# An early-fusion block on eight cores: direction 1's preparation one block later and in one batch on VectorE, and the image zeroed earlier in the DMA queue

**Profile.** The page is one execution under the profiler, slowest core; times in us unless marked ns, Lnnn a source line. Parts: engine busy times, 40 slices in busy tenths (PEclk is TensorE's granted clock), DMA queues, the critical chain, the costliest instruction groups (busy, mean ns, idle before and its releaser), DMA issues.

```text
span 104.0 us, 2304 instructions; the slowest of 8 cores (101.1 to 104.0 us)
## 1 busy us (share of the span) xinstructions
PE 91.8 (88%) x856; PEld 66.4 (64%) x856; DVE 76.1 (73%) x110; ACT 73.8 (71%) x182; POOL 60.2 (58%) x58
## 2 busy tenths in 40 slices
PE   4998999989949999999899688888888889999790
PEld 1384984834426875775566477777776677859380
DVE  0004288799987498689999999999999943578731
ACT  4001787899999936999996999999993013966640
POOL 7700997033099968771677699999999800400000
PEclk9999999999996699999999999999999999999999
DMA  2989859102787700039389100000000000000002
GB/s 62 235 171 280 226 113 361 34 22 21 222 159 216 286 9 1 6 67 302 90 211 365 56 6 0 0 0 6 0 0 6 0 0 0 0 3 0 0 0 71
DMA packets 6484, 9.39 MB, mean 90 GB/s; under 512 B 2778, under 2 KB 5085, under 8 KB 6474
## 3 DMA queue, kind: packets, MB, share of 16 engines
q1 hardware_dynamic: 6362, 9.16, 32.0%
q10 hardware_dynamic: 112, 0.09, 0.3%
HBM read 8.09 MB, written 1.17 MB: 89 GB/s over the span
## 4 chain that ended last, share of the span: by engine, by line
PE 38%; ACT 16%; DVE 15%; DMA 11%; issue 10%; POOL 7%; DVEq 0%; POOLq 0%
PE ps L935 37%; ACT dA L466 11%; DVE hs L772 7%; POOL hc L416 7%; DMA c_rows<-rows 6%; DMA cbc<-c_rows 5%; DVE dt L805 2%; ACT spe L487 1%; DVE hs L761 1%; ACT woutc L571 1%; DVE prob L914 1%; ACT spe L560 1%; DVE nmax L885 1%; DVE zT L822 1%; POOL warm L350 1%
## 5 line engine op out<-in xcount | busy, mean ns | idle before, releaser
L416 POOL TENSOR_TENSOR hc<-hs,cbc 128x912 f32<-128x912 f32 (+1 forms) x25 | 45.1, 1834 | 10.9 <-DMA cbc<-c_rows 3.2
L772 DVE TENSOR_TENSOR_SCAN hs<-dA,ps 128x912 f32<-128x912 f32 x21 | 42.0, 2039 | 3.9 <-PE ps L935 3.7
L466 ACT ACTIVATE dA<-dt,negA 128x226 f32<-128x226 f32 x96 | 37.2, 471 | 0.9 <-DVE dt L805 0.9
L935 PE MATMUL ps<-D,early 57*128 57x228 f32 x192 | 31.8, 410 | 3.8 <-DVE hs L772 2.5
L935 PEld LDWEIGHTS ps<-c,hc 64*114 64x114 f32 (+1 forms) x360 | 18.5, 136 | 7.2 <-POOL hc L416 3.0
L935 PE MATMUL ps<-c,hc 64*114 64x64 f32 (+1 forms) x360 | 20.9, 227 | 2.2 <-POOL hc L416 1.7
L935 PEld LDWEIGHTS ps<-D,early 57*128 57x128 f32 x192 | 15.2, 193 | 9.2 <-DVE hs L772 5.1
L935 PE MATMUL ps<-warm 128*128 128x512 bf16 (+1 forms) x34 | 8.8, 385 | 1.3 <-POOL warm L350 1.3
L375 POOL TENSOR_TENSOR D<-c 128x512 f32<-128x512 f32 (+1 forms) x4 | 3.8, 974 | 6.0 <-DMA c<-in_c 6.0
L935 PE MATMUL ps<-xin,D 128*128 128x228 f32 (+3 forms) x28 | 6.9, 375 | 0.0
L496 ACT ACTIVATE sq<-cenA 96x228 f32<-96x228 f32 x2 | 0.7, 385 | 8.0 <-DVE cenA L673 8.0
(11 more groups left out here) (173 smaller groups left out, 136.2 us busy)
## 6 DMA issues: line engine op xcount, KB each, us to landing
cbc<-c_rows SPq DMA_DIRECT2D x4, 456.0 KB, 5.4
cbc<-c_rows SPq DMA_DIRECT2D x2, 912.0 KB, 8.2
D<-d_img SPq DMA_DIRECT2D x6, 228.0 KB, 3.3
d_img<-blank SPq DMA_DIRECT2D x1, 912.0 KB, 9.4
early<-in_wtok SPq DMA_DIRECT2D x2, 288.0 KB, 4.5
win<-in_win SPq DMA_DIRECT2D x2, 288.0 KB, 6.6
wqk<-in_wqk SPq DMA_DIRECT2D x1, 312.0 KB
wout<-in_wout SPq DMA_DIRECT2D x1, 288.0 KB, 6.7
```

Of the source, the lines that this page charges most:

```text
L416: gp.tensor_tensor(o.rearrange("p (b n t) -> p b n t", b=n, t=T), x.rearrange("p (b n t) -> p b n t", b=n, t=T), c, ALU.mult).then_inc(s[" ...
L466: ac.activation(dst[:, n, :, lo:hi], bt(dt[:, d, i, :])[:, :, lo:hi], ACT.Exp, scale=negA[:, d, i, q * STATES + n:q * STATES + n + 1]).the ...
L772: ve.tensor_tensor_scan(o, a, b_, 0.0, op0=ALU.mult, op1=ALU.add).then_inc(s["hs"], B)
L935: return pe.matmul(o, w, x, start=start, stop=stop, **kw)
```

**Old kernel.**

| | us |
|---|---|
| median of 3 runs | 105.92 (105.37 to 107.69) |
| profiled execution, time | 106.82 |
| profiled execution, span of its slowest core (core 3) | 104.0 |
| spans of the 8 cores | 101.6, 102.9, 101.8, 104.0, 101.8, 103.3, 102.8, 101.1 |

**Computes.**

```python
h = concat([class_emb, patches(x) @ W]) + pos_emb        # 37 tokens
h = concat([h, txt], axis=1)                              # 114 tokens
# selective scan, both directions, d_inner = 384, 16 states
xin, z = split(layernorm(h) @ in_proj)
for d in (forward, backward):
    xc = silu(causal_depthwise_conv4(xin_d) + conv_bias_d)
    dt_r, Bm, Cm = split(xc @ x_proj_d)
    dt = softplus(dt_r @ dt_w_d + dt_b_d)
    # over the tokens t, for each channel and state:
    #   s = exp(dt * A) * s + dt * xc * Bm[t];  y[t] = sum_states(s * Cm[t])
    y_d = selective_scan(xc, dt, A_d, Bm, Cm) + xc * D_d
h = h + ((y_fwd + y_bwd) * silu(z)) @ out_proj
h = h + gated_masked_attention(layernorm(h))              # the tail
```

**Modification.** The steps of direction 1 stand one block later. VectorE's six steps for it (`spr` twice, its correction, `dt`, `dtu`) all stand behind block 9's scan, `dt` as one instruction over three channel groups and `dtu` as two; before they followed the scans of blocks 7 to 11. ScalarE's decays of a block stand ahead of the turned copies, and its first steps come after one decay of block 9. The third turned copy has a place of its own in `TURN`, the gate projection is cut in two, and the fill matmuls of the loop go from 6 and 6 to 30 and 20. In the DMA queue the image's zeroes no longer wait for the gate weights and the tail's weights are loaded after direction 0's fetches.

```diff
--- before.py
+++ after.py
@@ -48,16 +48,16 @@
 
 
 
-PE_AT = {'var': 8, 'gate': (9, 11), 'x_proj': 5, 'dt_proj': 6, 'dt_last': 7, 'dtu': (10, 11, 12), 'skip': (15, 20)}
-ACT_AT = {'var': 9, 'gate': (11, 15), 'silu': 5, 'rows': 6, 'first': 7, 'exp': 8, 'log': 9, 'turned': (11, 13, 14), 'dx': (11, 15), 'woutc': 15}
-DVE_AT = {'s1': (15, 17), 's2': 17, 'dt': (19, 21, 23)}
+PE_AT = {'var': 9, 'gate': (12, 15), 'x_proj': 6, 'dt_proj': 8, 'dt_last': 9, 'dtu': (11, 11, 12), 'skip': (18, 22)}
+ACT_AT = {'var': 10, 'gate': (15, 18), 'silu': 6, 'rows': 7, 'first': 9, 'exp': 9, 'log': 9, 'turned': (12, 12, 13), 'dx': (16, 19), 'woutc': 21}
+DVE_AT = {'s1': 19, 's2': 19}
 SPREAD0 = (0,)
 SOFT = ((0, 1), (1, DK))
 STEPS = len(SOFT)
 LAST_FILL = 2
 END_FILL = 1
 PRO_FILL = (2, 1, 0, 2, 2, 2)
-LOOP_FILL = {8: 6, 11: 6}
+LOOP_FILL = {9: 30, 10: 20}
 CONV_PE = 2
 XC_ORDER = (0, 2, 1)
 CONV_POOL = 2
@@ -241,7 +241,7 @@
 
         def turned_bank(i):
 
-            return bank(PREP, 128, B * 128, 256 * (i % 2))
+            return bank((PREP, TURN, PREP)[i], 128, B * 128, 256 * (i // 2))
 
         def scaled_input(d, i):
 
@@ -285,9 +285,6 @@
             sp.dma_start(wdt[2 * NS:NX + 1, :, :], wdt_in).then_inc(s["ld_wdt"], 16)
             sp.dma_start(wout[:], wout_in).then_inc(s["ld_wout"], 16)
             sp.dma_start(win[:, :, DI:2 * DI], win_in[:, :, DI:2 * DI]).then_inc(s["ld_winz"], 16)
-            for dst, src in ((wv, wv_in), (wp, wp_in), (wqk, wqk_in), (qc, qc_in), (mask, mask_in), (back, back_in)):
-                sp.dma_start(dst[:], src).then_inc(s["ld_tail"], 16)
-            sp.dma_start(wg2[HD:CM, :], wg2_in).then_inc(s["ld_tail"], 16)
 
             def c_store(d):
                 sp.wait_ge(s["rows%d" % d], 1)
@@ -310,7 +307,6 @@
                 sp.dma_start((D0, D1)[d][:, q * IMG:(q + 1) * IMG], d_img[:, q * IMG:(q + 1) * IMG])\
                   .then_inc(s["d%d_%d" % (d, q)], 16)
 
-            sp.wait_ge(s["ld_winz"], 16)
             sp.wait_ge(s["blank"], 1)
             sp.dma_start(d_img.rearrange("p (q n) -> p q n", q=GROUPS),
                          blank[:].rearrange("p (o n) -> p o n", o=1).to_broadcast([128, GROUPS, IMG]))\
@@ -324,6 +320,9 @@
             c_fetch(0, 2)
             for q in range(2, GROUPS):
                 img_fetch(0, q, 1)
+            for dst, src in ((wv, wv_in), (wp, wp_in), (wqk, wqk_in), (qc, qc_in), (mask, mask_in), (back, back_in)):
+                sp.dma_start(dst[:], src).then_inc(s["ld_tail"], 16)
+            sp.dma_start(wg2[HD:CM, :], wg2_in).then_inc(s["ld_tail"], 16)
             c_store(1)
             sp.wait_ge(s["bT1"], 1)
             cells(1, 0, 1)
@@ -425,10 +424,7 @@
                 gp.wait_ge(c_load(d, q), 16)
                 gp.wait_ge(s["hs"], k + n)
                 if DVE_AT["s2"] in range(k, k + n):
-                    gp.wait_ge(s["s2"], STEPS + 1)
-                for i in range(DK):
-                    if DVE_AT["dt"][i] in range(k, k + n):
-                        gp.wait_ge(s["dtuv"], DK + i + 1)
+                    gp.wait_ge(s["dtuv"], 2 * DK)
                 if k >= 2 * NHB:
                     gp.wait_ge(s["ysum"], times(k - 2 * NHB))
                 weigh(k, n)
@@ -529,8 +525,23 @@
             ac.wait_ge(s["turn"], 3)
             ac.activation(dtuT[:, 0, 2, :], bank(TURN, 128, B * 128, 256), ACT.Copy).then_inc(s["dT2"], 1)
             decay(2, range(1, STATES))
+            def first_steps():
+
+                ac.wait_ge(s["bt"], 2 * B)
+                ac.activation(bT[:, 1, :].rearrange("p (q b n) -> p b q n", q=GROUPS, b=B),
+                              bank(TURN, 128, B * NS).rearrange("p (b q n) -> p b q n", q=GROUPS, b=B), ACT.Copy)\
+                  .then_inc(s["bT1"], 1)
+                ac.wait_ge(s["dtp"], DK + 2)
+                ac.wait_ge(s["s2"], STEPS)
+                ac.activation(flat(spe[:, 0:2, :]), bank(PREP, 128, 2 * NT), ACT.Abs).then_inc(s["xabs"], 1)
+
             for m in range(3, BLOCKS):
-                decay(m)
+                if m == ACT_AT["first"]:
+                    decay(m, range(0, 1))
+                    first_steps()
+                    decay(m, range(1, STATES))
+                else:
+                    decay(m)
                 if m == ACT_AT["silu"]:
 
                     ac.preload_act_table(ACT.Silu)
@@ -545,14 +556,6 @@
                 if m == ACT_AT["rows"]:
                     ac.wait_ge(s["xp"], 2)
                     ac.activation(rows[0:NX, 1, :, 0:HALF], lanes(bank(TURN, NX)), ACT.Copy).then_inc(s["rows1"], 1)
-                if m == ACT_AT["first"]:
-                    ac.wait_ge(s["bt"], 2 * B)
-                    ac.activation(bT[:, 1, :].rearrange("p (q b n) -> p b q n", q=GROUPS, b=B),
-                                  bank(TURN, 128, B * NS).rearrange("p (b q n) -> p b q n", q=GROUPS, b=B), ACT.Copy)\
-                      .then_inc(s["bT1"], 1)
-                    ac.wait_ge(s["dtp"], DK + 2)
-                    ac.wait_ge(s["s2"], STEPS)
-                    ac.activation(flat(spe[:, 0:2, :]), bank(PREP, 128, 2 * NT), ACT.Abs).then_inc(s["xabs"], 1)
                 if m == ACT_AT["exp"]:
                     ac.wait_ge(s["dtp"], DK + 3)
                     ac.activation(spe[:, 2, :], bank(TURN), ACT.Abs).then_inc(s["xabs"], 1)
@@ -580,11 +583,10 @@
                     ac.wait_ge(s["rstdT"], 1)
                     ac.wait_ge(s["zp"], b + 1)
                     ac.activation(zT[:, b, :], gate_bank(b), ACT.Copy, scale=rstdT[:, b:b + 1]).then_inc(s["zc"], 1)
-                if m in ACT_AT["turned"]:
-
-                    i = ACT_AT["turned"].index(m)
-                    ac.wait_ge(s["turn"], DK + i + 1)
-                    ac.activation(dtuT[:, 1, i, :], turned_bank(i), ACT.Copy).then_inc(s["dTd"], 1)
+                for i in range(DK):
+                    if m == ACT_AT["turned"][i]:
+                        ac.wait_ge(s["turn"], DK + i + 1)
+                        ac.activation(dtuT[:, 1, i, :], turned_bank(i), ACT.Copy).then_inc(s["dTd"], 1)
             ac.preload_act_table(ACT.Silu)
             ac.wait_ge(s["zc"], B)
             ac.activation(flat(zT[:]), flat(zT[:]), ACT.Silu).then_inc(s["zs"], 1)
@@ -787,8 +789,7 @@
                     scan_pair(k // 2)
                 else:
                     scan(k)
-                if k in DVE_AT["s1"]:
-                    first, last = (0, 2) if k == DVE_AT["s1"][0] else (2, 3)
+                for first, last in ((0, 2), (2, 3)) if k == DVE_AT["s1"] else ():
                     ve.wait_ge(s["xexp"], STEPS + 1)
                     ve.scalar_tensor_tensor(flat(spr[:, first:last, :]), bank((PREP, TURN)[first // 2], 128, (last - first) * NT),
                                             0.0, flat(spe[:, first:last, :]), ALU.max, ALU.add).then_inc(s["s1"], 1)
@@ -797,17 +798,17 @@
                     ve.wait_ge(s["s1"], STEPS + 2)
                     ve.scalar_tensor_tensor(flat(spr[:]), flat(spw[:]), -1.0, flat(spr[:]), ALU.add, ALU.subtract)\
                       .then_inc(s["s2"], 1)
-                if k in DVE_AT["dt"]:
-
-                    i = DVE_AT["dt"].index(k)
                     ve.wait_ge(s["xlog"], STEPS + 1)
                     ve.wait_ge(s["s2"], STEPS + 1)
-                    ve.tensor_tensor(dt[:, 1, i, :], spl[:, i, :], spr[:, i, :], ALU.subtract).then_inc(s["dtv"], 1)
-                    ve.wait_ge(s["dtv"], DK + i + 1)
+                    ve.tensor_tensor(flat(dt[:, 1, :, :]), flat(spl[:]), flat(spr[:]), ALU.subtract).then_inc(s["dtv"], DK)
+                    ve.wait_ge(s["dtv"], 2 * DK)
                     ve.wait_ge(s["xcs"], 2 * DK)
                     ve.wait_ge(s["dT2"], 1)
-                    ve.tensor_tensor(dtu[:, i, :, 0:HALF], lanes(dt[:, 1, i, :]), lanes(xc[:, 1, i, :]), ALU.mult)\
-                      .then_inc(s["dtuv"], 1)
+                    for i0, i1 in ((0, 1), (1, DK)):
+                        ve.tensor_tensor(dtu[:, i0:i1, :, 0:HALF].rearrange("p i h c -> p (i h) c"),
+                                         dt[:, 1, i0:i1, :].rearrange("p i (h c) -> p (i h) c", c=HALF),
+                                         xc[:, 1, i0:i1, :].rearrange("p i (h c) -> p (i h) c", c=HALF), ALU.mult)\
+                          .then_inc(s["dtuv"], i1 - i0)
 
             ve.wait_ge(c_load(1, GROUPS - 1), 16)
             for k in range(ON_DVE, UNITS):
@@ -953,10 +954,11 @@
                     last = mm(o, win[:, k, 128 * j:128 * (j + 1)], x[0:CP, k, :], k == 0, k == CK - 1)
                 return last
 
-            def gate_proj(b):
-                for k in range(CK):
+            def gate_proj(b, ks):
+                for k in ks:
                     last = mm(gate_bank(b), cenA[0:CP, k, b * T:(b + 1) * T], win[:, k, DI:2 * DI], k == 0, k == CK - 1)
-                last.then_inc(s["zp"], 1)
+                if CK - 1 in ks:
+                    last.then_inc(s["zp"], 1)
 
             def x_proj(d, bk, order, ns=range(DK)):
```

(61 more changed lines are left out.)

**Outcome.** Slower: a run takes 1.2% more time than it did.

| | before | after |
|---|---|---|
| median of 20 runs, us | 106.09 | 109.9 |
| range, us | 104.99 to 117.41 | 106.36 to 116.05 |
| ratio after to before | | 1.012 (1.008 to 1.016) |
| span of the eight cores, profiled execution, us | 101.1 to 104.0 | 102.8 to 111.5 |

The kernel became slower. In the profiled execution core 3 kept the full clock (span 102.9 us), and core 0, with a mean granted clock of 0.939, set the end.

The account below looks back on a forecast made before the run. The loop of 24 blocks was taken as bound by VectorE's scans and GpSimd's weighting in lockstep, about 1.96 us a block. Savings of 1.3 + 1.6 + 0.5 = 3.4 us off 105.9 gave 102.5 us, range 101.0 to 104.5.

Parts of the forecast that it names:

- blocks 12 and on simply shift: Loop from block 12: VectorE's work on direction 1 ends before block 10, so later blocks only move; no cost counted.
- Earlier start: Start of the loop: slow cores begin weighting like core 0, at most 1.8 us, counted as 1.3 us.
- VectorE's steps in one batch: Blocks 7 to 12: steps and waits of 5.4 us become one 3.7 us batch after block 9, saving 1.6 us.
- The idle time before block 7: Before block 7's scan: 1.06 us idle, released by TensorE, belongs to the projections and may halve, saving 0.5 us.
- The inputs of the batch: Batch after block 9: ScalarE and TensorE inputs come about one block ahead, so it should not wait for them.
- The late image: Earlier block 15: direction 1's images arrive late; a loss of one microsecond there, giving 103.5 us, was not called unlikely.
- the way to a slower kernel: Later projections and 30 fill matmuls delay the batch a block, images come late: about 108.5 us; chance of slower 0.04.

Follow-up runs that it names:

- the small gate: The changed kernel with the gate projections cut to 48 of their 384 columns, the rest not computed: 109.71 us, 1.028 of the kernel before.

**Why the prediction was wrong.**

It forecast 102.5 us, 3.4 us under before; the kernel took 109.9 us, against 106.1 before (ratio 1.012). The gains were real but smaller. The step that failed is one that was given no cost: "All VectorE work on direction 1 ends before block 10, so blocks 12 and on simply shift." The first half of that sentence held. But the blocks did not simply shift, for two reasons: an image that came late, which is the main cause of the measured time, and a gate projection in the wrong place, which took away what a core with its image in time would have gained.

**Direction 1's second image came late for block 15.** TensorE waited 0 to 3.7 us for it by core, and behind the waits of 1.8 us and more the granted clock fell (cores 0, 1 and 5; at a wait of 1.0 us it did not). Storing direction 1's cells at once and fetching its images 0 and 1 ahead of the C rows removed these waits on all cores and brought the median from 109.9 to 106.5 us, the ratio from 1.012 to 1.0015. Here is the chain of waits on the core that waited longest (start us, us, what):

```profile
48.07 8.08 DMA d_img<-bT
...
56.17 7.23 DMA D<-d_img
...
63.53 9.61 PE ps L936 x50
```

A store of 8.08 us and a fetch of 7.23 us stand one behind the other; before, on that core, the fetch was issued at about 50.3 and landed in about 5.1 us, 4 us ahead of its use. The program issues the fetch only when the store has landed; here it followed 0.02 us behind. That a fetch has to wait for the completion of the store it reads from is what the Trainium skill says too (DMA: Bandwidth & Descriptors, "Two DMAs through the same engine are not ordered").

Two parts of the change make the image late, while block 12, from which block 15 follows, is reached 0.6 us sooner on this core and 1.6 us sooner on average. The copy that gives the cells comes at 42.0 us on average over the cores, before at 40.1. And the tail's weights now stand ahead of the cells in the queue: with the new queue order alone in the kernel before, and the copy still at 39.9 us, the last image fetches were issued at 53.4 us on average, against 51.8 before and 54.8 in the changed kernel. So the order alone makes them 1.6 us later, where the whole change makes them 2.9 us later. The store itself, from its issue to the fetch, is little longer (8.4 us on average against 7.9); why the fetch took 7.23 us was not tried.

The wait is paid again in clock. The stretches of the same core (columns: TensorE, weight loads, VectorE, ScalarE, GpSimd busy, then clock, DMA share, GB/s):

```profile
60.00:64.00 4.00, 0.47 (x2) 0.50 (x4) 1.87 (x1) 4.00 (x12) 3.62 (x2) 0.79 0.51 176
64.00:68.00 4.00, 4.00 (x30) 2.79 (x27) 1.84 (x1) 1.08 (x3) 0.00 (x0) 0.50 0.00 0
...
72.00:76.00 4.00, 4.00 (x34) 2.55 (x33) 1.73 (x2) 2.78 (x8) 1.96 (x1) 0.51 0.00 0
```

After 3.70 us of idle the clock stood at its 1.2 GHz level (0.50) for about 12 us. A block took 4.3 us there, as VectorE on the same core shows, and the core ended at 111.5 us:

```profile
66.16 2.05 DVE L774 TENSOR_TENSOR_SCAN hs<-dA,ps 128x912 f32<-128x912 f32 x1 [4.29 <-PE ps L936]
70.50 2.06 DVE L774 TENSOR_TENSOR_SCAN hs<-dA,ps 128x912 f32<-128x912 f32 x1 [2.28 <-POOL hc L415]
```

**The gate projection moved from where TensorE had room to where it had little.** This is the main cause of the missing gain on cores that had their image in time. Before, its two products (about 1.6 us each) stood behind blocks 9 and 11, where VectorE's preparation made blocks 2.9 to 3.2 us long. In the changed kernel its four halves of 0.83 us stand behind blocks 12, 13, 15 and 16, which ran at 1.96 us with TensorE waiting only 0.3 us a block. Before, from block 12's scan to the first single scan, on core 0:

```profile
55.27 17.60 DVE L772 TENSOR_TENSOR_SCAN hs<-dA,ps 128x912 f32<-128x912 f32 x9
72.79 6.05 DVE L761 TENSOR_TENSOR_SCAN hs<-dA,ps 128x456 f32<-128x456 f32 x6
```

That is 17.52 us on every core. In the changed kernel a core that does not wait for its image takes 19.89 us, 2.4 us more. With the images of direction 1 fetched first, cutting the gate to 48 of 384 columns (the rest is not computed) took the kernel from 106.5 to 104.7 us, and this stretch from 19.89 to 18.15 us. Putting the late gate alone into the kernel before made the stretch 19.70 us, on six of eight cores, while the blocks that the gate had left (7 to 12) took 15.12 us against 15.15: there it had cost nothing.

The terms of the sum, point by point:
- Earlier start, counted 1.3 us: the mechanism was right, the size was not. The new order of the queue alone gave 0.9935, or 0.7 us. One core of before already started unhindered, and its span of 101.6 us was near the least; of the late cores four got back 0.4 to 0.7 us of their delay by block 12. Core 3, from which the forecast took its rows, did not: behind its late start the granted clock stood at 0.53 and 0.62 from 32 to 36 us, and block 12 came 2.4 us behind the unhindered core's, though its weighting had begun 1.85 us behind.
- VectorE's steps in one batch, counted 1.6 us: the batch took 3.78 us as worked out (3.7), and it wasn't held back by the fill matmuls, but the time from block 7's scan to block 12's fell only from 15.15 to 14.14 us, by 1.0 us. The sum left out that handing over still costs: waits of 0.20 and 0.21 us remain before the scans of blocks 9 and 12.
- The idle time before block 7, counted 0.5 us: hardly there. Taken with block 6's it went from 0.93 + 0.35 to 0.43 + 0.71 us. From block 3's scan to block 7's, an unhindered core took 9.27 us before and 8.98 after: 0.3 us.
- The inputs of the batch came in time, as said.
- The late image was in the prediction, as a loss of one microsecond or, with a batch held back, the way to a slower kernel (108.5 us); its chance was put far too low, and the clock that falls behind such a wait was left out. That 108.5 lies near the measured time is in part luck: the batch was not held back. The gate was given no cost at all, though the diff moves it.
- With these sizes the sum comes out: 0.7 + 1.0 + 0.3 gained and 2.4 lost behind block 12 make an estimated 106.1 + 0.4 = 106.5 us, as measured with the images first (in those rounds the kernel before took 106.8, so the agreement is no closer than that); the late image and the clock behind it add the other 3.4 us.

That both the gate and the image act stood up in these runs; the rival, ScalarE late because the decays now stand ahead of the turned copies, fell: with the small gate ScalarE's order was unchanged, and the wait of 0.78 us before block 13 that the profile puts down to it shrank to 0.27 us.

**What to carry to other kernels.**

When steps are gathered into one pause, ask what else lived in the old pauses: work moved out of them into a steady loop is paid for as far as it exceeds the engine's free time per round (here four pieces of 0.83 us, with 0.3 us free a block, cost 2.2 us). And when a consumer comes sooner while its producer comes later, follow the whole transfer chain in time, on the core where it takes longest; place small transfers that others depend on ahead of large ones that have time, and look at what a transfer moved back in the queue now stands in front of. A wait of TensorE costs more than its length if the clock falls behind it.

**What the runs showed of the hardware.**

- The granted clock stayed at 0.50 to 0.51 from 64 to 76 us, while TensorE was shown busy 4.00 of every 4.00 us. The Trainium skill (TensorE: Matmul & The Clock Gate, "What's actually happening") says that the throttled state is the default and that activity releases it. The fall around the idle stretch of 3.70 us agrees. With TensorE shown busy all the time the clock still stayed low for 12 us, so a full busy row is no sign that the clock is back.
- A busy share of 2.31 in 4.00 us without one long gap (the longest wait was 1.59 us) was also followed by half clock (0.57 over the next 4 us), when the gate was taken out of blocks 9 and 11. In the run with the small gate, TensorE's idle stretches before block 15 of 1.83, 1.95, 2.16 and 2.22 us on four cores were followed by half clock, and core 5, idle for 1.34 us, kept 1.000. No fixed length is to be read from these five.
- Two stores of 5.3 KB each, in pieces of four floats, took 8.08 us behind two fetches of 456 KB. With no such fetch ahead, two stores of 7.1 KB each took 4.8 to 5.8 us on the eight cores, from their issue to the fetch that waits for them. Two of 1.8 KB each, on the same measure, took 2.0 to 2.7 us before, and up to 5.6 us with the tail's weights loaded just ahead of them.
